# Second-weight product, layer statistics and routing projection of a graph and mixture-of-experts kernel: three passes over the rows put into one pipeline

### What does this kernel compute?

```python
# graph convolution, end: weights W2 (128 x 256), sum over edges already taken
x = x + _L0_gnn_ref(_layernorm(x), L0_gnn_W1, L0_gnn_b1, L0_gnn_W2, L0_gnn_b2, edge_index)
# mixture of experts, start
z = _layernorm(x)                       # (x - mean) / sqrt(var + 1e-5), rows of 256
gate_logits = z @ Wg + bg + bias        # 8 experts
topk_vals, topk_idx = top_k(gate_logits, 2)
```

### What was edited?

The three stages become one stage, behind the clearing of the semaphores, which moves ahead of the products. The blocks are cut into five batches (0, 4, 9, 15, 21, 26): VectorE takes the ends of the statistics (`ends`, `finish`) of a batch once its blocks are in, and ScalarE takes a batch's square roots. TensorE does the first ten products, then weaves the other sixteen, two at a time, between the transposes (`turn`) and routing products (`gate`). ScalarE writes normalised rows straight into Z, where they are transposed from and stored from, so the staging buffer and VectorE's copy into Z fall away; a row block may only be written once the two blocks of AT under it have been multiplied. The 8 logits of 13 blocks gather in one PSUM tile, and the biases are added once per 13 blocks. Waiting for the experts' weights (`moe_in`) moves from a stage of its own to TensorE and SyncE within the new stage. All loops of the stage are unrolled.

```diff
-                with ExitStack() as ph2:
-                    po = [ph2.enter_context(nc.psum_tensor(f"h2_po{k}", [P, 512], F32)) for k in range(4)]
-                    product, taken = sem("h2_product"), sem("h2_taken")
-                    block = ph2.enter_context(nc.Block())
-
-                    @block.tensor
-                    def _(pe):
-                        for b in range(BLOCKS):
-                            wait_count(pe, taken, b - 3)
-                            nc.tensor.matmul(po[b % 4][:, 0:D], AT[:, b * P:(b + 1) * P], gw2[:, 0, :], start=True, stop=True)\
-                                .then_inc(product, 1)
-
-                    @block.vector
-                    def _(dve):
-                        for b in range(BLOCKS):
 ...
+            recycle()
+
+            with ExitStack() as ph2:
+                EDGES = [0, 4, 9, 15, 21, BLOCKS]
 ...
+                def batch_of(b):
+                    return max(g for g in range(len(EDGES) - 1) if EDGES[g] <= b)
+
+                @block.sync
+                def _(sp):
+                    for b in range(BLOCKS):
+                        sp.wait_ge(z_set, b + 1)
+                        sp.dma_start(z_d[b * P:(b + 1) * P, :], Z[:, b, :]).then_inc(z_out, 16)
+                    sp.wait_ge(z_out, 16 * BLOCKS)
+                    sp.wait_ge(moe_in, 16 * (6 + 2 * EXP))
+
+                @block.tensor
+                def _(pe):
+                    def second(b):
+                        if b >= BLOCKS:
+                            return
+                        wait_count(pe, taken, b - 3)
+                        nc.tensor.matmul(po[b % 4][:, 0:D], AT[:, b * P:(b + 1) * P], gw2[:, 0, :], start=True, stop=True)\
+                            .then_inc(product, 1)
+
+                    def turn(b):
+                        if b >= BLOCKS:
+                            return
+                        pe.wait_ge(z_set, b + 1)
+                        wait_count(pe, zt_set, b - 1)
+                        for c in range(KC):
+                            last = nc.tensor.transpose(pt[b % 2][:, c, :], Z[:, b, c * P:(c + 1) * P], ident[:, :])
+                        last.then_inc(turned_, 1)
+
+                    def gate(b):
+                        pe.wait_ge(zt_set, b + 1)
+                        for c in range(KC):
+                            last = nc.tensor.matmul(pg[b // HALF][:, b % HALF, :], zt[:, b % 2, c, :], wg[:, c, :], start=(c == 0),
+                                                    stop=(c == KC - 1))
+                        last.then_inc(gated, 1)
+
+                    done = EDGES[2] + 1
+                    for b in range(done):
+                        second(b)
+                    pe.wait_ge(moe_in, 16 * (6 + 2 * EXP))
+                    turn(0)
+                    second(done)
+                    turn(1)
+                    second(done + 1)
+                    for b in range(BLOCKS):
+                        second(done + 2 + 2 * b)
+                        gate(b)
+                        second(done + 3 + 2 * b)
+                        turn(b + 2)
+
+                @block.scalar
+                def _(act):
+                    def root(g):
+                        act.wait_ge(var_set, g + 1)
+                        at = slice(EDGES[g], EDGES[g + 1])
+                        nc.scalar.activation(stat[:, at], stat[:, at], ACT.Sqrt).then_inc(root_set, 1)
+
+                    def normed(b):
+                        if b >= BLOCKS:
+                            return
+                        act.wait_ge(ends_ready, batch_of(b) + 1)
+                        act.wait_ge(product, min(2 * b + 2, BLOCKS))
+                        nc.scalar.activation(Z[:, b:b + 1, :], X[:, b:b + 1, :], ACT.Identity, scale=scale[:, b:b + 1],
+                                             bias=shift[:, b:b + 1]).then_inc(z_set, 1)
+
+                    root(0)
+                    root(1)
+                    for b in range(AHEAD):
+                        normed(b)
+                    for b in range(BLOCKS):
+                        act.wait_ge(turned_, b + 1)
+                        wait_count(act, gated, b - 1)
+                        nc.scalar.activation(zt[:, b % 2, :, :], pt[b % 2][:, :, :], ACT.Copy).then_inc(zt_set, 1)
+                        for g in range(2, len(EDGES) - 1):
+                            if b + AHEAD + 2 == EDGES[g]:
+                                root(g)
+                        normed(b + AHEAD)
+
+                @block.vector
+                def _(dve):
+                    link = Chain(dve, chain)
+
+                    def ends(g):
+                        dve.wait_ge(seen, EDGES[g + 1])
+                        at = slice(EDGES[g], EDGES[g + 1])
+                        even, odd = halves[:, at, 1], halves[:, at, 4]
+                        link(nc.vector.tensor_tensor(scale[:, at], even, odd, ALU.subtract))
+                        link(nc.vector.tensor_tensor(scale[:, at], scale[:, at], scale[:, at], ALU.mult))
+                        link(nc.vector.tensor_tensor(stat[:, at], halves[:, at, 2], halves[:, at, 5], ALU.add))
+                        link(nc.vector.tensor_scalar(stat[:, at], stat[:, at], 1.0 / D, EPS, ALU.mult, ALU.add))
+                        nc.vector.scalar_tensor_tensor(out=stat[:, at], in0=scale[:, at], scalar=0.25, in1=stat[:, at],
+                                                       op0=ALU.mult, op1=ALU.add).then_inc(var_set, 1)
+                        link(nc.vector.tensor_tensor(shift[:, at], even, odd, ALU.add))
+
+                    def finish(g):
+                        at = slice(EDGES[g], EDGES[g + 1])
+                        dve.wait_ge(root_set, g + 1)
+                        link(nc.vector.reciprocal(scale[:, at], stat[:, at]))
+                        nc.vector.scalar_tensor_tensor(out=shift[:, at], in0=shift[:, at], scalar=-0.5, in1=scale[:, at],
+                                                       op0=ALU.mult, op1=ALU.mult).then_inc(ends_ready, 1)
+
+                    def logits(k):
+                        some = slice(k * HALF, (k + 1) * HALF)
+                        dve.wait_ge(gated, (k + 1) * HALF)
+                        link(nc.vector.tensor_tensor(logit[:, some, :], pg[k][:, :, :],
+                                                     bg[:, :].unsqueeze(1).broadcast_to([P, HALF, EXP]), ALU.add))
+                        link(nc.vector.tensor_tensor(logit[:, some, :], logit[:, some, :],
+                                                     bias[:, :].unsqueeze(1).broadcast_to([P, HALF, EXP]), ALU.add))
+
+                    for b in range(BLOCKS + 1):
+                        if b < BLOCKS:
                             dve.wait_ge(product, b + 1)
                             nc.vector.scalar_tensor_tensor(out=X[:, b:b + 1, :], in0=po[b % 4][:, 0:D].unsqueeze(1),
                                                            scalar=dinv[:, b:b + 1], in1=X[:, b:b + 1, :], op0=ALU.mult,
                                                            op1=ALU.add).then_inc(taken, 1)
-                            if b > 0:
-                                dve.wait_ge(taken, b)
-                                stats_of(X, b - 1)
-                        dve.wait_ge(taken, BLOCKS)
-                        stats_of(X, BLOCKS - 1)
-
-            norm_stats("ln1")
-            recycle()
-
-
-            with ExitStack() as ph2:
-                block = ph2.enter_context(nc.Block())
-
-                @block.sync
-                def _(sp):
-                    sp.wait_ge(moe_in, 16 * (6 + 2 * EXP))
-
-
-            def add_bg(dve, b, po, chain, at):
-
-                nc.vector.tensor_tensor(logit[:, bass.ds(b, 1), :], po[:, 0:EXP].unsqueeze(1), bg[:, :].unsqueeze(1), ALU.add)\
-                    .then_inc(chain, 1)
-                dve.wait_ge(chain, at + 1)
-                return nc.vector.tensor_tensor(logit[:, bass.ds(b, 1), :], logit[:, bass.ds(b, 1), :],
-                                               bias[:, :].unsqueeze(1), ALU.add)
-            project("gate", Z, KC, [(wg, EXP)], add_bg, 1, norm_of=X, stores=((z_d, Z),))
+                        if b > 0:
+                            dve.wait_ge(taken, b)
+                            stats_of(X, b - 1).then_inc(seen, 1)
+                            for g in range(len(EDGES) - 1):
+                                if b == EDGES[g + 1]:
+                                    ends(g)
+                                if b == min(EDGES[g + 1] + 1, BLOCKS):
+                                    finish(g)
+                    for k in range(2):
```

More of the change, by code:

```diff
@@ new lines, in gnn_program @@
+            with ExitStack() as ph2:
+                EDGES = [0, 4, 9, 15, 21, BLOCKS]
+                AHEAD = 3
+                HALF = BLOCKS // 2
+                zt = ph2.enter_context(nc.sbuf_tensor("g_zt", [P, 2, KC, P], F32))
+                po = [ph2.enter_context(nc.psum_tensor(f"g_po{k}", [P, 512], F32)) for k in range(4)]
```

(31 more changed lines are left out.)

### What did one profiled run look like?

How to read it: one execution, slowest core, us unless ns; L and a number is a source line. 1 busy time by engine, 2 the same in 40 slices (tenths; PEclk the granted TensorE clock), 3 DMA queues, 4 the chain that set the end, 5 groups by cost and what they waited for, 6 DMA issues and landing times. The chain is left out here.

```text
span 1931.8 us, 34510 instructions
## 1 busy us (share of the span) xinstructions
PE 1589.4 (82%) x9047; PEld 1146.7 (59%) x9048; DVE 1294.8 (67%) x2641; ACT 652.0 (34%) x1593; POOL 728.4 (38%) x749
## 2 busy tenths in 40 slices
PE   3499999799977399996886888888888888719997
PEld 2367777566646266664673555555555555518886
DVE  8789666512235622223886889899889887784983
ACT  3465555510005022221340333333333323646332
POOL 7300000003000122222707777777777772644010
PEclk9699999999985599998896999999999999869999
DMA  5322223135582012222638777777777772400001
GB/s 157 29 103 120 114 113 122 52 135 187 190 305 71 14 63 65 65 62 69 197 130 235 214 216 212 208 217 207 213 203 210 208 213 72 126 1 37 0 0 66
DMA packets 111145, 252.36 MB, mean 131 GB/s; under 512 B 23358, under 2 KB 62643, under 8 KB 110587
## 3 DMA queue, kind: packets, MB, share of 16 engines
q0 software_dynamic: 39456, 126.82, 23.6%
q1 hardware_dynamic: 62895, 115.31, 17.3%
q10 hardware_dynamic: 8652, 8.43, 1.5%
HBM read 198.15 MB, written 52.75 MB: 130 GB/s over the span
## 5 line engine op out<-in xcount | busy, mean ns | idle before, releaser
L1987 PE MATMUL a_pm<-a_msg,a_oh 128*128 128x264 f32 x832 | 287.3, 460 | 0.1
L2057 ACT ACTIVATE a_total<-a_pm x416 | 162.5, 391 | 364.1 <-PE a_pm L1987 331.1
L1930 POOL DMA_INDIRECT early<-kv_d,src_i x198 | 220.5, 1113 | 105.8 <-issue 59.2
L1964 PE MATMUL a_pq<-a_Q,a_oht 128*128 x1248 | 204.5, 298 | 44.1 <-DVE a_oht L2127 24.4
L1964 PEld LDWEIGHTS a_pq<-a_Q,a_oht 128*128 128x128 bf16 x1248 | 125.3, 102 | 134.7 <-issue 102.0
L311 PE MATMUL b_pc<-G,X 128*128 128x384 bf16 x925 | 196.4, 326 | 0.0
L575 ACT ACTIVATE X<-b_pb 128x400 bf16<-128x400 f32 x296 | 148.5, 504 | 107.9 <-PE b_pb L915 107.6
L747 DVE TENSOR_TENSOR early<-iota_k,slot_key 128x1600 bf16<-128x1600 bf16 x148 | 146.5, 990 | 53.4 <-PE b_pb L915 53.2
L915 PE MATMUL b_pb<-early,oh_b 128*128 128x200 bf16 x1184 | 153.2, 253 | 13.2 <-DVE early L747 11.2
L1930 POOL DMA_INDIRECT X<-kv_d,src_i x130 | 147.6, 1136 | 39.6 <-issue 39.0
L1987 PEld LDWEIGHTS a_pm<-a_msg,a_oh 128*128 128x128 f32 x832 | 135.8, 205 | 32.0 <-issue 7.0
(11 more groups left out here) (419 smaller groups left out, 3030.4 us busy)
## 6 DMA issues: line engine op xcount, KB each, us to landing
cg_d<-X SPq DMA_DIRECT2D x33, 800.0 KB, 3.4
c_ring<-cg_d SPq DMA_DIRECT2D x33, 800.0 KB, 4.4
a_dlrow<-dlr_d SPq DMA_DIRECT2D x26, 512.0 KB, 5.9
m_w<-in_L_ffn_W SPq DMA_DIRECT2D x16, 512.0 KB, 9.6
y_d<-m_y SPq DMA_DIRECT2D x56, 128.0 KB, 1.7
kv_d<-a_kv SPq DMA_DIRECT2D x26, 260.0 KB, 2.2
a_brk<-brk_d SPq DMA_DIRECT2D x416, 4.0 KB
X<-in_x ACTq DMA_DIRECT2D x2, 3072.0 KB
```

The lines of the kernel that those rows point to most:

```text
L1930: pool.indirect_dma_start(kvr[g % KV // 2][:, g % 2, :], None, kv_d[:, :], bass.IndirectOffsetOnAxis(ap=src_i[:, g:g + 1], axis=0))\
L1964: done = nc.tensor.matmul(pq[p % PQ][:, k, :], oht[:, i % 2, 2 * j + k, :], q_rows[:, m * D:][:, bass.ds(where[k], D)], start=(k == 0 and ...
L1987: nc.tensor.matmul(pm[:, bass.ds(banks["at"][k % 8], VW)], oh[:, k, :], msg[:, s % MSGS, :], start=False, stop=False, skip_group_check=Tru ...
L2057: nc.scalar.activation(total[:, bass.ds(banks["to"][k % 8], VW)], pm[:, bass.ds(banks["of"][k % 8], VW)], ACT.Copy).then_inc(taken, 1)
```

### What were the times without the change?

| | before |
|---|---|
| time, median of 3 runs | 1933.16 us (1932.35 to 1934.48) |
| the profiled execution's own time | 1934.41 us |
| its span in the trace | 1931.8 us |
| mean granted TensorE clock over the span | 0.913 |
| busy share of the span: TensorE matmuls, VectorE, ScalarE, GpSimd | 82%, 67%, 34%, 38% |
| first second-weight matmul starts at | 566.26 us |
| last bias added to a logit at | 623.29 us |

### What did the forecast say?

The prediction took TensorE at half clock to limit the old routing, with the gain from overlap and fewer barrier and square-root waits. Its terms made 53 to 54 us against 59.7, about 6 us gained: 1927.5 us, range 1921 to 1935 us.

### What happened to the run time?

| | before | after |
|---|---|---|
| time, median of 4 runs each | 1933.3 us (1932.35 to 1934.48) | 1920.8 us (1919.38 to 1922.31) |
| the profiled execution's own time, and its span | 1934.41 us, 1931.8 us | 1919.38 us, 1916.9 us |
| mean granted TensorE clock over the span | 0.913 | 0.917 |
| first product to the first instruction behind the changed stages | 59.7 us (566.26 to 625.96) | 47.6 us (566.71 to 614.32) |

What follows compares the result with a forecast made beforehand.

Steps and rivals of the forecast that it cites:

- the limit of the old routing stretch: In the old 30 us routing stretch, TensorE at half clock is the limit, about 1.17 us a block; ScalarE needs only 0.97 us.
- the start: At the merged stage's beginning, the first transpose starts about 13 us in, and TensorE idles some 3 us there.
- the size: The whole new stage takes 53 to 54 us against 59.7 us, a gain of about 6 us.
- the overlapped stretch: Where products and routing are woven: 0.67 us a product, 0.8 to 0.9 us a routing block, about 17 us in all.
- clearing of the semaphores: Ahead of the products, the clearing now comes first and takes about 1.3 us.
- first product to first transpose: VectorE does ten blocks and two batch ends, ScalarE both square roots; the first transpose starts about 13 us in.
- sixteen products woven with seven routing blocks: In the woven part, products at 0.67 us and routing blocks at 0.8 to 0.9 us take about 17 us.
- nineteen routing blocks: After the woven part, nineteen blocks remain at 1.0 to 1.17 us each, about 21 us.
- last product to the next stage: The tail after the last routing blocks takes about 1 us, since the last store has left earlier.
- the price of a product: In the woven part, a product costs 0.67 us: two passes of 0.33 us at full clock.
- The way to the other side: First batches' wait drops the clock; woven part at half clock: products 11 us more, routing 2 us; about 1940 us.

### Why was the prediction right in direction and short in size?

**The main cause.** Put into one pipeline, the products and the routing leave TensorE at full clock for eleven of the 26 routing blocks, where it had been at half clock for all of them, and idle for less time. For the same 208 matmuls of the stage, TensorE was busy for 49.00 us before and 40.28 us after, and idle for 10.7 and 7.3 us: of the stage's 12.1 us, 8.7 us are shorter busy time and 3.4 us less waiting. As an estimate from the steps in the traces, some 5.5 us of the busy time come from the clock: a routing block took 1.17 us before, while now six blocks run at full clock among the products, at 0.59 us of TensorE's time each, and five behind them at 0.76 us. The rest lies in part in the products, which before went at VectorE's pace, at 0.7 us each, and take 0.43 to 0.52 us between routing work at full clock. No run holds the clock apart from the order of work in the woven part, so this division of the busy time is an estimate.

The first transpose, which before had to wait for all statistics, a barrier and the square roots, now comes 12.6 us after the first product instead of 25.6 us, and TensorE weaves sixteen of the 26 products between the routing blocks. With the merged stage but all products ahead of the routing, the stage took 51.9 us, against 59.7 us before and 47.6 us with the weave, and the kernel 0.28% less time than before instead of 0.65% less. So of the stage's 12.1 us, 7.8 go with the merged stages and batches and 4.3 with the weave; in whole times the weave's part is the larger one, so the division is rough. Merging alone guarantees nothing: with all products first and all five square roots ahead of ScalarE's loop, TensorE was idle for 4.9 us in front of the routing, the clock was at half speed behind that wait, the stage took 59.7 us, and the time was no different from before (ratio 1.0003).

**Right: the limit of the old routing stretch.** The prediction said that TensorE at half clock sets 1.17 us a block there, not ScalarE and not VectorE's copy into Z. The changed kernel has no such copy, and where its routing runs at half clock a block still takes 1.17 us. With an unread product added to each of 18 blocks of the tail (the nineteen routing blocks behind the last product), the clock stayed at 1.00 and a block took 1.10 us, less than the 1.17 us without the added work.

**Right: the start.** The first transpose was forecast about 13 us in, with TensorE idle for some 3 us before it. It came at 12.6 us, with 5.0 us idle: ScalarE asks for two square roots before its first row, and waited 4.89 us for the statistics of the second.

**Wrong: the size.** The step that failed is the size of the overlapped stretch: the sum took a product woven into the routing at 0.67 us and the routing block beside it at 0.8 to 0.9 us, and the trace shows 0.43 to 0.52 us and 0.59 us. The stage was put at 53 to 54 us and took 47.6 us, and the time of 1920.8 us fell just under the range of 1921 to 1935 us. Term by term:

| term of the sum | predicted | measured |
|---|---|---|
| clearing of the semaphores | 1.3 us | 1.3 us from the last weight load to the first product, where it was 0.44 us; not in the 47.6 us |
| first product to first transpose | 13 us | 12.6 us (566.71 to 579.26) |
| sixteen products woven with seven routing blocks | 17 us | 14.1 us (579.26 to 593.36) |
| nineteen routing blocks | 21 us | 19.8 us (593.36 to 613.13) |
| last product to the next stage | 1 us | 1.2 us (613.13 to 614.32) |
| sum | 53.3 us, given as 53 to 54 us | 47.6 us, without the clearing |

The largest miss is the price of a product. It was taken as 0.67 us, two passes of 0.33 us at full clock, from a window in which TensorE was busy for 2.93 of 3.00 us. But that stretch went at VectorE's pace: its scaling and statistics took 3.00 of the 3.00 us, and the weight loads only 1.32 us. Woven into the routing, a product takes 0.52 or 0.43 us (586.55 to 587.07, 587.29 to 587.72), and a step of two products and a routing block 1.54 us, where the prediction's prices make 2.1 to 2.2 us. As an estimate at these prices the whole term, sixteen products and seven routing blocks, would be about 11.7 us. It took 14.1 us because its beginning was slow: from 579 to 582 us the granted clock was 0.50, and from 582 to 586 us 0.81. So the miss of 2.9 us is a larger one in the prices, partly cancelled by a slow start that the sum left out. The Trainium skill, in "Perfetto Trace Analysis", section "Identifying the Most-Contended Engine", says that the busy share of matmuls is not a good measure of headroom, since matmuls are pipelined, and that the weight loads' busy share is among those to use. The traces agree: the loads were busy 44% of that window (1.32 of 3.00 us) and 91% of the woven part (6.34 of 7.00 us), while the matmuls stood at 98% and 100%.

The second miss, 1.2 us, is the tail: the first five of its blocks still ran at full clock, at 0.76 us, where 1.0 to 1.17 us had been put on all nineteen. The terms are thus 4 to 5 us too long in all, with the clearing counted on both sides. The forecast of 1927.5 us was 6.7 us above the measured time, and the rest lies in no term of the sum: the forecast rounded the gain from 6.4 us down to about 6 us, and what remains is no more than the spread of the runs (1919.4 to 1922.3 us).

**The way to the other side.** It was said that the wait for the first batches might drop the clock and that the woven part would then run at half clock, at 1940 us. The first half came true: the granted clock was 0.50 from 577 to 582 us. But it was back at 1.00 by 586 us, with two products woven into each routing block, so only the beginning of the woven part paid. The price put on it was also misread. It took a pass at half clock as 0.67 us, twice the 0.33 us at full clock; the row it names has six passes in 2.00 us at a clock of 0.50, which is about 0.33 us again. In the kernel before with an unread product added to each routing block, which ran at 0.50, a product added 0.96 us to a block, so 0.48 us a pass, against 0.22 to 0.26 us in the woven part at full clock. The clock did double a pass, but from a price lower than the one that was doubled.

### What carries over to other kernels?

An engine that a profile shows busy all the time may still run at another engine's pace: before pricing its work in a new place, look for a partner that fills the same window to the full, and at the weight loads beside the matmuls. When stages are merged, look first at which wait keeps the next stage's engine idle; here one wait of 4.9 us, with the lower clock that followed it, cost the stage 7.8 us, as much as the merging had gained. Compare TensorE's busy time as well as its idle time before and after: here the same matmuls took 8.7 us less of it, in part since eleven of 26 routing blocks, those among the products or right behind them, ran at full clock.

### What did the runs show of the hardware that was not expected?

Much the same mixture of work, one 128x256 fp32 product with each block of transposes and routing products, ran at two levels of the clock. In the changed kernel with unread products added to its tail it followed a full-clock stretch, and the granted clock stayed at 1.00 from 597 to 612 us. In the kernel before with the same products added, in the profiled execution, it followed an idle stretch and ran 50 us at 0.50, with TensorE busy for all of it. The two traces differ in what went before, but the kernels differ in more than that, and other executions of the second were as fast as 1929.8 us. So it is not shown that the clock at the start decides.

A stream of fp32 transposes and of routing products of 8 columns, with no wider work in it, also left TensorE busy at half clock: 29.06 of 30.00 us in the kernel before and 15.00 of 15.00 us in the tail of the changed one, both at a granted clock of 0.50.
